# Y's scale of two from a fixed bound of A, computed once, in place of a maximum per batch

## The diff under test

Each of the 512 terms of A's sum is a product of components of two unit vectors, so A lies within a bound that depends on the number of rows alone. The scale of Y is derived from that bound and the bound of Q, once, where the other weight scales are made, and kept in `S_Y` and `U_Y`; `qcol` and `Y_IN` carry it. Per batch, the square of A, the maximum over partitions on GpSimd, the arithmetic of the scale and its multiplication into A are removed. The instructions of `pow2` are three on a single column.

```diff
@@ -41,6 +41,8 @@
 EPS = 1e-5
 Z_SCALE = 1024.0
 G = 4
+
+A_BOUND = 1.01 * (S + 1) / 2
 ACT_SCALED = 1
 GROUPS = J // G
 
@@ -656,7 +656,11 @@
                     done(dve.tensor_scalar(cb_all[:], cb_all[:], col(S_H2), None, ALU.mult))
 
                     done(dve.scalar_tensor_tensor(col(QB2), col(N_Q), float(D), bound_all[:, 2:3], ALU.mult, ALU.add))
-                    done(dve.tensor_scalar(col(QB2), col(QB2), 2.0, None, ALU.mult))
+                    done(dve.tensor_scalar(col(QB2), col(QB2), 2.0 * A_BOUND ** 2, None, ALU.mult))
+                    pow2(col(QB2), col(S_Y), col(U_Y))
+                    done(dve.tensor_tensor(col(U_Y), col(U_Y), col(U_OUT), ALU.mult))
+                    done(dve.tensor_tensor(col(Y_IN), col(S_Y), col(U_IN), ALU.mult))
+                    done(dve.tensor_scalar(qcol[:], qcol[:], col(S_Y), None, ALU.mult))
 
                     done(dve.tensor_tensor(col(TMP), bound_all[:, 5:6], bound_all[:, 6:7], ALU.mult))
                     done(dve.tensor_tensor(col(TMP2), col(N2), col(N2), ALU.mult))
@@ -770,17 +774,7 @@
                 link(b, dve.tensor_copy(asq[:, 0:2], acol[:, 0:2]))
                 dve.scalar_tensor_tensor(acol[:, 0:1], asq[:, 0:1], 0.5, asq[:, 1:2], ALU.add, ALU.add)
                 link(b, dve.scalar_tensor_tensor(acol[:, 1:2], asq[:, 0:1], 0.5, asq[:, 1:2], ALU.add, ALU.subtract))
-                dve.tensor_tensor(asq[:], acol[:], acol[:], ALU.mult).then_inc(a_sq, 1)
-                dve.wait_ge(a_max, b + 1)
-                link(b, dve.tensor_reduce(yscale[:, 0:1], amax[:], AX.X, ALU.max))
-                link(b, dve.tensor_tensor(yscale[:, 0:1], yscale[:, 0:1], col(QB2), ALU.mult))
-                link(b, dve.tensor_scalar(yscale[:, 1:2].bitcast(I32), yscale[:, 0:1].bitcast(I32), 1, HALF_EXP,
-                                          ALU.logical_shift_right, ALU.bitwise_and))
-                dve.tensor_scalar(yscale[:, 2:3].bitcast(I32), yscale[:, 1:2].bitcast(I32), -1.0, SCALE_BITS, ALU.mult, ALU.add)
-                link(b, dve.tensor_scalar(yscale[:, 3:4].bitcast(I32), yscale[:, 1:2].bitcast(I32), 1.0, UNSCALE_BITS, ALU.mult, ALU.add))
-                link(b, dve.tensor_scalar(acol[:], acol[:], yscale[:, 2:3], None, ALU.mult))
-                dve.tensor_tensor(yscale[:, 3:4], yscale[:, 3:4], col(U_OUT), ALU.mult)
-                dve.tensor_scalar(au[:], acol[:], col(U_IN), None, ALU.mult)
+                dve.tensor_scalar(au[:], acol[:], col(Y_IN), None, ALU.mult)
                 link(b, dve.tensor_tensor(ab[:], acol[:], qcol[:], ALU.mult))
 
             def q_value(b, q, tmp, order):
@@ -802,7 +796,7 @@
                 name = f"O{t}"
                 full(dve, name, b)
                 ps = bank_of(name)
-                link(b, dve.scalar_tensor_tensor(ps[:], ps[:], yscale[:, 3:4], ga[:], ALU.mult, ALU.mult))
+                link(b, dve.scalar_tensor_tensor(ps[:], ps[:], col(U_Y), ga[:], ALU.mult, ALU.mult))
                 dve.tensor_tensor(xa[:, t], ps[:], xa[:, t], ALU.add).then_inc(free_of(name), 1)
 
             def x1_stats(b, t):
@@ -1114,11 +1108,6 @@
                     residual_start(b, j - 4)
 
             def attend(j, b):
-                if j == 9:
-
-                    pool.wait_ge(a_sq, b + 1)
-                    pool.tensor_tensor(a_seen[:], asq[:], asq[:], ALU.add)
-                    pool.partition_all_reduce(amax[:], asq[:], P, RMAX).then_inc(a_max, 1)
                 if j == 13:
                     h2_low(b, 0, vt)
                 if j == 14:
```

More of the change, by code:

```diff
@@ L77 @@
 LN_STEPS = 3 + RSQRT_STEPS
-CHAIN = LN_STEPS + 2 * (2 + LN_STEPS + 1) + T * (5 + RSQRT_STEPS) + 8 + T + 2 * LN_STEPS + 1
+CHAIN = LN_STEPS + 2 * (2 + LN_STEPS + 1) + T * (5 + RSQRT_STEPS) + 3 + T + 2 * LN_STEPS + 1
 POOL_CHAIN = T * (2 + 3)
@@ L125, in adaln_block @@
         acol, asq, au, ab, qcol = (sb(n, [P, C]) for n in ("acol", "asq", "au", "ab", "qcol"))
-        amax, a_seen = sb("amax", [P, C]), sb("a_seen", [P, C])
-        yscale = sb("yscale", [P, 4])
         cbs = sb("cbs", [P, 2, C])
@@ L137, in adaln_block @@
         (N_IN, N_OUT, N_Q, S_IN, U_IN, S_OUT, U_OUT, QB2, S_H2, U_H2, N2, S_HID, U_HID, S_W2, U_W2, U_FIN,
-         TMP, TMP2) = range(18)
+         TMP, TMP2, S_Y, U_Y, Y_IN) = range(21)
         def col(k, n=1):
@@ L198, in adaln_block @@
         z1_ready, z1_hi, resid = map(sem, ("z1_ready", "z1_hi", "resid"))
-        squares, cross, prod_ready, a_sq, a_max = map(sem, ("squares", "cross", "prod_ready", "a_sq", "a_max"))
+        squares, cross, prod_ready = map(sem, ("squares", "cross", "prod_ready"))
         y_hi, y_lo, z2_ready, h2_hi, h2_lo = map(sem, (
```

## The program it belongs to

```python
# x: (16, 512, 512); W_in: (512, 1536); W_out: (512, 512)
h = layernorm(x) * (1 + ca) + sa
Xn = layernorm(h, gamma, beta)
Q, K, V = split(Xn @ W_in + b_in, 3)
K, V = rotary(K), rotary(V)
A = sum over the 512 rows of (K / |K|) * (V / |V|)     # one row of 512 numbers per batch
A = 0.5 * A + 0.5
Y = A[:, None, :] * Q
x = x + ga * (Y @ W_out + b_out + h)
# then: layernorm, modulate, silu(h W1^T) * (h W3^T), Hadamard transform, W2, residual
```

## Where the time went without the edit

| | |
|---|---|
| time, median of three runs | 3167.4 us (3164.27 to 3169.16) |
| profiled execution, span | 3166.3 us |
| TensorE matmul (PE) busy | 2868.6 us, 91% |
| VectorE (DVE) busy | 1836.1 us, 58% |
| GpSimd (POOL) busy | 883.5 us, 28% |
| ScalarE (ACT) busy | 631.3 us, 20% |
| DMA | 78.14 MB, mean 25 GB/s |

### Its profile

One profiled execution on the slowest core, in us unless ns is written; L12 is line 12 of the kernel. 1 busy time (PEld: TensorE's weight loads), 2 busy tenths in 40 slices (PEclk: granted clock), 3 DMA queues, 4 the chain that ended last, 5 costly groups with the idle time before them and its releaser, 6 DMA issues.

```text
span 3166.3 us, 40494 instructions
## 1 busy us (share of the span) xinstructions
PE 2868.6 (91%) x13268; PEld 1333.6 (42%) x13268; DVE 1836.1 (58%) x4596; ACT 631.3 (20%) x1142; POOL 883.5 (28%) x854
## 2 busy tenths in 40 slices
PE   6367899999989999998999999899999989999999
PEld 2233444444444444444444444444444444444444
DVE  5967547464655746465574746557474655747431
ACT  5331212111121112111121111112111111211111
POOL 1543314132231413223141312314131321413111
PEclk9678999999999999999999999999999999999999
DMA  7100000010101001010100101010010101001000
GB/s 272 53 14 24 1 31 11 1 41 1 41 1 41 1 1 41 1 41 1 41 1 1 41 1 41 1 41 1 1 41 1 41 1 41 1 1 41 1 17 14
DMA packets 39631, 78.14 MB, mean 25 GB/s; under 512 B 4368, under 2 KB 5648, under 8 KB 38880
## 3 DMA queue, kind: packets, MB, share of 16 engines
q1 hardware_dynamic: 39392, 75.02, 6.8%
HBM read 58.10 MB, written 16.91 MB: 24 GB/s over the span
## 4 chain that ended last, share of the span: by engine, by line
PE 33%; issue 26%; DVE 21%; POOL 8%; DMA 4%; ACT 2%; DVEq 1%; POOLq 0%; SPq 0%; ACTq 0%
PE bank L407 3%; PE bank L408 3%; PE bank L409 3%; DMA xa<-in_L_attn_X 3%; PE gate_ps L407 3%; PE acc L428 2%; PE gate_ps L408 2%; PE gate_ps L409 2%; PE lin_ps L409 2%; PE lin_ps L407 2%; PE lin_ps L408 2%; PE acc L429 2%; PE acc L430 2%; DVE hid L889 2%; DVE rs_t L683 2%
## 5 line engine op out<-in xcount | busy, mean ns | idle before, releaser
L1132 POOL TENSOR_TENSOR hl<-hid,hl 128x512 f16<-128x512 f32 x256 | 312.0, 1219 | 1579.1 <-ACT hl L1020 1472.8
L889 DVE SCALAR_TENSOR_TENSOR hid<-lin_ps,u,hid 128x512 f32<-128x512 f32 x256 | 191.4, 748 | 381.3 <-PE lin_ps L409 360.6
L407 PE MATMUL gate_ps<-h2t,w 128*128 128x512 f16 x1024 | 388.9, 380 | 17.8 <-issue 13.0
L407 PE MATMUL lin_ps<-h2t,w 128*128 128x512 f16 x1024 | 388.3, 379 | 17.4 <-DVE hid L889 17.4
L409 PE MATMUL gate_ps<-h2t,w 128*128 128x512 f16 x1024 | 388.8, 380 | 7.7 <-issue 7.7
L428 PE MATMUL acc<-w2t,hl 128*128 128x512 f16 x1024 | 389.3, 380 | 0.2 <-POOL hl L1132 0.2
L408 PE MATMUL gate_ps<-h2t,w 128*128 128x512 f16 x1024 | 388.7, 380 | 0.0
L429 PE MATMUL acc<-w2t,hl 128*128 128x512 f16 x1024 | 388.6, 379 | 0.0
L430 PE MATMUL acc<-w2t,hl 128*128 128x512 f16 x1024 | 388.2, 379 | 0.0
L409 PE MATMUL lin_ps<-h2t,w 128*128 128x512 f16 x1024 | 388.1, 379 | 0.0
L408 PE MATMUL lin_ps<-h2t,w 128*128 128x512 f16 x1024 | 388.1, 379 | 0.0
(11 more groups left out here) (224 smaller groups left out, 4218.0 us busy)
## 6 DMA issues: line engine op xcount, KB each, us to landing
xa<-in_L_attn_X SPq DMA_DIRECT2D x16, 1024.0 KB, 5.3
block_out<-xb SPq DMA_DIRECT2D x64, 256.0 KB, 2.4
w2t<-in_L_ffn_W SPq DMA_DIRECT2D x8, 1024.0 KB, 7.1
w<-in_L_wmod SPq DMA_DIRECT2D x6, 1024.0 KB, 13.6
ca<-mod_rows SPq DMA_DIRECT2D x16, 256.0 KB, 5.6
sa<-mod_rows SPq DMA_DIRECT2D x16, 256.0 KB, 5.7
ga<-mod_rows SPq DMA_DIRECT2D x16, 256.0 KB, 5.9
gb<-mod_rows SPq DMA_DIRECT2D x16, 256.0 KB, 4.2
```

Of the source, the lines that this page charges most:

```text
L407: pe.matmul(ps, lh, rh, start=k == 0, stop=False)
L889: dve.scalar_tensor_tensor(hid[:], lin_ps[:], u3[:, j:j + 1], hid[:], ALU.mult, ALU.mult).then_inc(hid_done, 1)
L1132: pool.tensor_tensor(hl[:, j % 2, 1], hid[:], hl[:, j % 2, 0], ALU.subtract).then_inc(lo_done, 1)
```

## Timing with the edit

Faster: a run takes 3.9% less time than it did.

The changed kernel takes 3040.1 us (median; 3037.8 to 3043.6) against 3165.8 for the kernel before, measured beside it: a ratio of 0.9608, with a 95% interval of 0.9594 to 0.9622. That is 126 us less; the forecast of 3048 us, made from the 3167.4 us measured before, stood for 119. The profiled execution of the changed kernel has a span of 3035.8 us.

What follows compares the result with a forecast made beforehand. The prediction took the matmul engine (91% of the span) to bound the kernel; about 108 us in 15 batches plus 10 in batch 0, less about 1 for added instructions, led to 3048 us, range 3036 to 3062.

Steps and rivals of the forecast that it cites:

- The idle time before Q2: Before Q2 in each later batch: VectorE writes vt before TensorE asks, so the whole wait of about 4.75 us goes.
- The clock: Q2's twelve matmuls: without the idle time the granted clock does not drop from 1.00 to 0.50, 2.4 us more.
- The sum for a steady batch: Idle time and clock before and in Q2 together: 7.1 to 7.3 us a batch, times 15, about 108 us.
- Batch 0: First batch: GpSimd resumes W2's transforms sooner and TensorE's 11.7 us wait ends sooner; estimated gain 10 us.
- six added instructions: Small instructions added once, in the preparation: a cost of about 1 us.
- The way to a slower end: Wait moves to a later Q or O product, low clock stays, preparation lengthens the start: 3174 us; slower 0.01.

Runs made afterwards that it cites:

- that with the constant: The kernel before, with GpSimd's maximum, its square and VectorE's wait taken out and a constant written once in its place, scale arithmetic kept each batch: 3042.6 us.

## Review

### Why the prediction was right in direction and range, and where it missed

**The cause.** In each batch TensorE waited until VectorE had scaled the product Q0 out of its PSUM bank into vt, as the product Q2 goes into the same bank, and VectorE waited for a maximum over partitions on GpSimd that, with its 5.9 us of idle time ahead, ended 6.8 us after the start of the square that feeds it. With the maximum out and all the scale arithmetic kept, the kernel took 3042.6 us, the same as the changed kernel's 3040.1 within the spread of either. With the square, the maximum and the wait for it put back into the changed kernel, it took 3147.2 us, against 3068.5 when the same maximum was computed and nobody waited for it in its batch. The wait for the maximum is the main cost: of the 7.67 us that a steady batch gained, 4.75 are TensorE's idle time there and 2.4 the low clock behind it. The arithmetic that went with it lengthened the wait by about 1.2 us a batch only because it stood behind the maximum (with the wait back and the arithmetic out, TensorE waited 3.57 us a batch, against 4.75); without the maximum it costs the loop nothing.

**The idle time before Q2: right.** The forecast was that VectorE would write vt before TensorE asks, so that about 4.75 us a batch go. After the change it is written 2.9 us ahead, and no steady batch waits for it.

**The clock: right.** The forecast was that Q2's twelve matmuls, 4.97 us at the low clock after the idle time, take 2.6 us once TensorE isn't idle. They take 2.59 us in the last batch, and in no steady batch is one of them at the low clock. With the wait left in the kernel before and filled by matmuls whose result is thrown away, the granted clock stayed at 1.00 and the kernel took 3130.3 us, 35 less than before, against 15 times 2.4, or 36.

**The sum for a steady batch: a little low.** 7.1 to 7.3 us were forecast; a batch went from 183.83 to 176.17 us, 7.67 less, or 115 us in 15 batches against 108. The rest is a term that the forecast did not have: TensorE's wait for hid, which VectorE writes, ahead of the second product of the hidden layer fell from 17.4 to 10.0 us over the run, 0.5 a batch. That it is this term is read from the waits; it wasn't tried by itself. It does not go with the removed wait for vt: with that wait put back and the arithmetic left out it was 9.5 us, with the arithmetic kept and the maximum out 11.8. Why it fell stays open.

**Batch 0: the term that was mis-sized.** The forecast was 10 us, less 1 for six added instructions; it named TensorE's 11.7 us wait for vt, which ends sooner, and GpSimd, which resumes W2's transforms sooner, and did not work the 10 us out from either. Batch 0 gained 15.4. The wait for vt is not what set its end: in the run in which the maximum was computed but read by nobody, that wait was down to 2.24 us, and batch 0 still ended at 276.2 us, as before. With GpSimd's part taken out of that run it ended at 262.1, so 14.1 of the 15 us are GpSimd's. In the kernel before GpSimd was held for 13.4 us in batch 0 (from the start of the instruction ahead of the maximum, at 209.05, to the next transform, at 222.47), and W2's transforms were the longer chain. The six instructions take 1.2 us of VectorE's time; what they add to the span was not tried.

**The way to a slower end: it did not come.** The fear was that the wait moves to a later product that VectorE feeds, and that the low clock stays. After the change no steady batch waits for a Q or O product, and no float16 matmul of 512 columns is at the low clock in the 15 steady batches, but for 13 at their very start, in the first hidden products behind batch 0 (7 before).

**The total: close, with some luck.** The terms, 108 and 10 less 1, add up to 117 us, which leads from 3167.4 to 3050 us; for the other 2 us of the forecast of 3048 no term was given. The two profiled spans lie 130.5 us apart, some 7 us more than the terms in the loop and 6 in batch 0. The two measured medians lie 5 us closer together than these spans. Without these 2 and 5 us, 3048 would have been further from 3040.1.

### What to carry to other kernels

A short instruction on GpSimd is priced with the idle time on both its sides (here 0.39 us of work, 5.9 us of idle time before and 7.1 behind); who waits for it and what stands behind it in GpSimd's queue are two separate costs. When a wait of TensorE is removed, count the low clock behind it as well: here it was about a third of the loop's gain. Where two chains end together, as in batch 0, the value of a wait isn't its length; ask which chain would end last without it.

### What the runs showed of the hardware that was not expected

An addition of one VectorE instruction of 0.16 us a batch to the changed kernel, with a wait that had long ended and three small buffers, cost 16 us. The longer of TensorE's two waits for z1t in a batch, at another place of the loop, grew from between 1.88 and 1.91 us to between 1.97 and 1.99. After the shorter waits the clock fell in none of the 15 batches of the changed kernel, and in none of the 45 of the kernel before, of that with the constant and of that with the filled wait (1.88 to 1.92 us there). After the longer ones it fell in 9 of 15, in 8 of 15 with the maximum computed too, and in 7 of 15 with VectorE waiting for it, each time for eight or nine matmuls, most of them at 0.63 us in place of 0.38. That the length of this wait decides is read from these traces; it was not tried by itself. So a kernel that is this close to a fall of the clock can lose half a per cent by an edit that costs nothing by itself. Why VectorE reached z1t later stays open: in each steady batch one pause in its chain of small instructions ahead of z1t is 0.29 to 0.31 us in the three kernels with the longer wait, and 0.21 to 0.24 in the four others.

While GpSimd transformed W2 in batch 0, some of VectorE's smallest instructions on the way to vt took up to 2.3 us, against 0.15 to 0.23 for the same instructions in the loop. In the loop of the changed kernel 75 other VectorE instructions of two columns took 0.8 to 1.1 us, each of them beside a running instruction of GpSimd; others of that size ran beside GpSimd at their usual 0.15 to 0.17. With the scale arithmetic kept and the maximum out, batch 0 ended 4.0 us later than with both out, although the same arithmetic cost nothing in the loop. That GpSimd's transforms are the cause was not tried.
